# Pair products in eight pieces, a fourth score bank and a last tile in two halves, in a two-layer adaLN transformer kernel

## The chip, the cores and the metric

The kernel runs on the 8 cores of one Trainium2 chip. Two cores share a sample: each holds all 512 tokens of it for the keys and values, and puts out 256 of them. Nothing is sent from core to core. The metric is the device time of the slowest core, in microseconds.

## The reference

Four samples of 512 tokens and 512 columns pass two transformer layers. In each, six rows of modulation come from a product of a conditioning vector with a 512 x 3072 matrix. Cut to what matters:

```
mod = (silu(c) @ wmod).reshape(B, 6, 1, -1)        # one for each layer
sa, ca, ga, sb, cb, gb = the six rows              # ga, gb: kept away from 0 by 0.25, sign kept
h = layernorm(x) * (1 + ca) + sa;  x = x + ga * attention(h)
h = layernorm(x) * (1 + cb) + sb;  x = x + gb * ffn(h)
```

Layer 0's attention has 8 heads of 8 columns and no mask; its FFN is a 512 x 512 product plus low-rank experts (8 of rank 16) weighted by a router with top 8 of 15. Layer 1's attention is causal with 32 query heads and 8 key heads of 16 columns; its FFN is a 512 x 512 product plus 8 low-rank experts weighted by a softmax over products of two projections (wQK). All is float32.

## The kernel before, in words

The five engines run programs written out by hand; only semaphores order them. TensorE's program is the schedule: everything of the other engines is named after the bank "job" that TensorE fills (`filled`) or that a reader has drained (`drained`, `free`). There are eight PSUM banks: X0, X1, X2 for query-major scores, K0, K1, K2 for key-major scores, T for transposes and other short things, A for values. `job_table` counts, for each bank, which job comes when, so that a wait is a wait on a constant.

**Modulation.** The six rows of a layer are made in three pairs, numbered 0 to 2 for layer 0 and 3 to 5 for layer 1. A pair is a product of `silu` with four chunks of 128 rows of `wmod` (`mod_sum(n, cs)`, line 1158): four matmuls of 256 columns per chunk, in four column strips. ACT copies the sums out (`mod_rows`, lines 623 and 627). Pairs 1 and 4 are the gate rows: POOL bounds them (`bounded_gates`, lines 512 to 518). A row then goes to DRAM (`rows_out`, line 371) and back to all 128 partitions (`rows_to_all`, line 380), on SP's DMA queue or ACT's. With pair 1's rows POOL multiplies the output weights, the FFN weights and biases (line 522), splits the FFN weights into a high and a low part for TensorE's faster format (lines 529, 532), gates more, and splits the experts' matrix (lines 552, 554). Only behind that, in its program, stands the variance and the power for the second norm (`deviation`, lines 496, 498), without which DVE (`normed`, line 882) has no tile for TensorE's transposes (`turned(1, 0)`, line 1204).

SP's queue, behind the first loads: gate rows of pair 1 to all, `load_pair(3)`, the key and query weights of layer 1, rows of pair 2 to all, the value and output weights of layer 1. Each `rows_to_all` waits first for its row in DRAM.

**First attention.** It runs in 32 units, one for each head and tile of 128 keys. In unit u TensorE makes one key-major product (`key_major0`, line 1266, into a K bank; ACT makes the exponential, line 712), up to two query-major products ahead of time (`query_major0`, line 1248, into an X bank; DVE takes the row maxima, line 955), every fourth unit value products for two tiles (`values0`, line 1285), and what the table `BETWEEN0` names for this unit: `mx` turns maxima into rows (line 1256; waits for DVE's split, line 906), `pm` is a piece of pair 1, `ms` a whole pair, `pk` the transposes of the first strips (line 1295). `ROWS_OUT0` says behind which unit ACT issues which pair's row to DRAM. Pair 1 collects in bank A, which the value products then use; pair 2 in T.

**Layer 0 behind it.** The output projection (line 1379), then for each of four token tiles: transposes of the normed tile, base products in high and low parts (`base_high0`, lines 1394 and 1395, `base_low0`, line 1400), expert products (lines 1407 to 1411), the transposes of the weighted experts (`weighted_turned`, line 1447) and their products (`low_rank0`, line 1454).

**Second attention.** The same in 48 units, with causal masks: line 1572 with the mask product 1574, query-major line 1553, DVE line 1090, ACT line 813, values 1592, strips 1601, maxima 1561, and table `BETWEEN1`: `q` is half of a query projection (line 1502), `sk` and `sq` are stacks of keys and queries (lines 1208, 1211), `tr` turns divided values (line 1610). `DIVIDED1` says behind which query-major job DVE divides.

**The end.** Layer 1's FFN in the same parts, for two token tiles. The second tile's sum is y3.1: eight high products (1394, 1395), one of the experts (1696), four low ones (1400), 512 columns each. DVE then adds it in two halves of 256 columns (line 1140), and SP puts each out behind its sum (line 468).

Of the kernel before, what the change touches and what calls it, by code (L numbers as in the profile page):

```python
# [71 lines left out]
GATE_PAIRS = (1, 4)  # L72
PAIR_OF = {1: 2, 2: 3, 3: 5}

BETWEEN0 = [(3, "pm", 1, 0), (4, "pm", 1, 1), (6, "mx", 2), (9, "ms", 2),
            (14, "mx", 3), (22, "mx", 4), (23, "pk", 0)]
ROWS_OUT0 = {8: 1, 10: 2}
UNITS1 = KV * len(KM1)

BETWEEN1 = [(0, "q", 2, 0), (1, "mx", 0, 1), (1, "q", 2, 1), (2, "q", 3, 0), (3, "q", 3, 1), (4, "sk", 1, 2), (6, "sq", 2, 0), (8, "mx", 1, 0),  # L80
            (10, "mx", 1, 1), (12, "sq", 2, 1), (14, "sk", 1, 3), (16, "sq", 3, 0), (18, "mx", 2, 0), (20, "sq", 3, 1), (22, "mx", 2, 1),
            (25, "ms", 5), (28, "tr", 0), (30, "mx", 3, 0), (34, "mx", 3, 1), (38, "tr", 1), (45, "tr", 2)]


def job_table():

    table, jobs, reads_done = {}, {}, {}

    def add(job, bank, reads=1):
        n, r = jobs.get(bank, 0), reads_done.get(bank, 0)  # L90
        table[job] = (bank, n, r, r + reads)
        jobs[bank], reads_done[bank] = n + 1, r + reads

    add("ms0", "A"), add("mc0", "T", 2)
    for c, bank in enumerate(("X0", "X1", "X2", "K0")):
        add(f"t0.{c}", bank)
    add("qk0", "K1", 2), add("v0", "K2")
    add("sq0.0", "T", 2), add("sk0.0", "A", 4), add("sk0.1", "K0", 4), add("sq0.1", "A", 2), add("ms1", "A")
    for n in range(STEPS * 2 * TT):
        add(f"x0.{n}", f"X{n % 3}")  # L100
        add(f"e0.{n}", f"K{n % 3}")
    add("mx0.0", "T"), add("mx0.1", "T")
    for _, what, *which in BETWEEN0:
        if what == "ms":
            add(f"ms{which[0]}", "T")
        elif what != "pm":
            add(f"{what}0.{which[0]}", "T", 2 if what == "pk" else 1)
    add("pv0.0", "A"), add("pv0.1", "A")
    add("pk0.1", "T", 2), add("ms3", "K2")
    add("tr0.0", "X0"), add("tr0.1", "A")  # L110
    for q, bank in enumerate(("X1", "X2", "K0", "K1")):
        add(f"y0.{q}", bank, 2)
    for q in range(TT):
        add(f"h1.{q}", ("T", "K2")[q % 2], 2)
    add("ar0.0", "A", 2), add("ar0.1", "X0", 2)
    for q, bank in enumerate(("X1", "X2", "K0", "K1")):
        add(f"y1.{q}", bank)
    add("w1.0", "T"), add("w1.1", "K2")
    for q in range(TT):
        add(f"h2.{q}", ("T", "A")[q % 2])  # L120
    add("v1", "K0"), add("k1", "K2", 2), add("q1.0", "X1", 2), add("q1.1", "K1", 2)
    add("ms4", "X0")
    add("sk1.0", "X2", 2), add("sq1.0.0", "X0"), add("sq1.0.1", "A")
    add("sk1.1", "K2", 2), add("sq1.1.0", "A"), add("sq1.1.1", "K1")
    add("q1.2", "A", 2)
    for n in range(STEPS * len(QM1)):
        add(f"x1.{n}", f"X{(n + 1) % 3}", len(QM1[n % len(QM1)][2]))
        add(f"e1.{n}", f"K{n % 3}")
    add("mx1.0.0", "T")
    for _, what, *which in BETWEEN1:  # L130
        if what in ("mx", "sq"):
            add(f"{what}1.{which[0]}.{which[1]}", "T")
        elif what == "ms":
            add(f"ms{which[0]}", "T")
        elif what == "tr":
            add(f"tr1.{which[0]}", "T")
        elif what != "q":
            add(f"{what}{which[0]}.{which[1]}", "T", 2)
    add(f"tr1.{STEPS - 1}", "T")
    for kh in range(KV):  # L140
        add(f"pv1.{kh}", "A"), add(f"pk1.{kh}", "A", 2)
    add("y2.0", "X1", 2), add("y2.1", "X2", 2)
    add("h3.0", "K2", 2), add("h3.1", "A", 2)
    add("ar1", "X2"), add("s0", "T", 2), add("s1", "X0", 2)
    add("y3.0", "X1"), add("y3.1", "K0", 2), add("w3", "K1")
    return table


# [18 lines left out]
def build(nc, t):  # L167
    with ExitStack() as ctx:
# [217 lines left out]
        def _(sp):  # L386
# [75 lines left out]
            rows_out(sp, 5)  # L462
            rows_to_all(sp, 5)
            for u in range(UT):
                parts = column_parts(u)
                for i, part in enumerate(parts):
                    drained(sp, f"y3.{u}", len(parts) - 1 - i)
                    sp.dma_start(t["out"][u * P:(u + 1) * P, part], xq[:, u, part]).then_inc(ld["out"], 16)
            sp.wait_ge(ld["out"], 16 * (UT + 1))

# [147 lines left out]
        def _(act):  # L618
# [84 lines left out]
            for u in range(UNITS0):  # L703
# [11 lines left out]
                if u < 2:  # L715
                    filled(act, "sq0.1")
                    copy(QS0[0:STACK, 2 + u, :], "sq0.1", bank("sq0.1")[0:STACK, :])
                between(BETWEEN0, u, {"ms": mod_rows, "mx": maxima0, "pk": lambda g: None,
                                      "pm": lambda n, part: mod_rows(n) if part else None})
                if u in ROWS_OUT0:  # L720
                    rows_out(act, ROWS_OUT0[u])
                if u == 20:
# [112 lines left out]
        def _(dve):  # L835
# [299 lines left out]
                .then_inc(drain("w3"), 1)  # L1135
            for u in range(UT):
                dve.wait_ge(s_xb, TT + u + 1)
                filled(dve, f"y3.{u}")
                for part in column_parts(u):
                    dve.tensor_tensor(xq[:, u, part], xq[:, u, part], bank(f"y3.{u}")[:, part], ALU.add).then_inc(drain(f"y3.{u}"), 1)  # L1140

        @block.tensor
        def _(pe):
# [200 lines left out]
            for u in range(UNITS0):  # L1344
# [5 lines left out]
                if u >= 7 and u % 4 == 3:  # L1350
# [1 line left out]
                    values0(at // TT, at % TT)  # L1352
                    values0(at // TT, at % TT + 1)
                between(BETWEEN0, u, {"ms": mod_sums, "mx": maxima_turned0,
                                      "pm": lambda n, part: mod_sum(n, (2 * part, 2 * part + 1)),
                                      "pk": strips_turned0})
            for kt in range(2, TT):
                values0(STEPS - 1, kt)
# [110 lines left out]
            experts0(2)  # L1469
            base_high0(2, (2, 3))  # L1470
            experts0(3)
            weighted_turned(0)
            base_low0(2)
            low_rank0(0)
            base_high0(3, (0, 1, 2, 3))
            base_low0(3)
            weighted_turned(1)
            mod_sum(4, (0,))
# [203 lines left out]
                                   stop=(c == CH - 1 and k == 2))  # L1682
            mm.then_inc(fill("ar1"), 1)
            wide_low(bank("y3.0")[:, :], token_tile(0), h3L, w_hi, False)
            free(pe, "y3.1")
            wide_high(bank("y3.1")[:, :], token_tile(1), h3R, w_hi, w_lo, (0, 1))
            free(pe, "w3")
            pe.wait_ge(s_hw, 1)
            for at in range(UT):
                mm = pe.transpose(bank("w3")[:, at * P:(at + 1) * P], hw[:, at, :], ident[:, :])  # L1690
            mm.then_inc(fill("w3"), 1)
            wide_high(bank("y3.1")[:, :], token_tile(1), h3R, w_hi, w_lo, (2, 3))
            pe.wait_ge(s_wg, 2 * (CH + 1))
            drained(pe, "w3")
            pe.matmul(bank("y3.0")[:, :], hwT[:, 0, :], wB[:, :], start=False, stop=True).then_inc(fill("y3.0"), 1)
            pe.matmul(bank("y3.1")[:, :], hwT[:, 1, :], wB[:, :], start=False, stop=False)
            wide_low(bank("y3.1")[:, :], token_tile(1), h3L, w_hi, True).then_inc(fill("y3.1"), 1)


# [68 lines left out]
```

## Time and profile before

| | |
|---|---|
| median of 3 runs | 201.06 us (200.07 to 201.09) |
| the profiled execution's own time | 201.28 us |
| its span, slowest core (7) | 199.4 us |
| spans of cores 0 to 7 | 199.3, 197.1, 198.0, 197.6, 197.6, 199.2, 199.1, 199.4 us |
| mean granted clock, cores 0, 5, 6, 7 | 0.989, 0.991, 0.989, 0.991 |
| mean granted clock, cores 1 to 4 | 1.000 |
| busy shares, core 7 | TensorE 91%, VectorE 57%, ScalarE 47%, GpSimd 39% |

The profile follows one execution. Its span runs from the first to the last instruction; the 1.9 us beside it are the launch's. A row of the timeline has a start in us, a length in us (of all instructions merged in it), the engine, the line, out<-in, the number of instructions, and in brackets how long the engine stood idle before it and what ended that. PE is TensorE, DVE VectorE, ACT ScalarE, POOL GpSimd; ACTq and SPq are their DMA issues. Matmuls overlap their followers, so the length of a row reaches some way into the next one.

### The profile page before, as it was taken

The page shows a single profiled execution, that of the slowest core. Times are in us where ns is not written, and L with a number is a line of the kernel's source. Part 1 is how long each engine was busy: PE and PEld are TensorE (multiplying, and loading weights), DVE is VectorE, ACT ScalarE, POOL GpSimd, SP SyncE. Part 2 cuts the span into 40 slices and gives each one's busy share as a digit, 9 for nine tenths or more (in the row PEclk, how much of TensorE's full clock was granted, in tenths as well). Part 3 has the DMA queues.
Part 4 walks back from the last instruction along what each step waited for, and adds up shares of the span by engine and source line. Part 5 has one row for each costly group of instructions (what it writes and reads, how often), then busy time and mean ns, then how long its engine had stood idle before and what let it go on. Part 6 is the DMA issues. An engine that isn't in the chain of part 4 may idle for free. (4 is left out here: it accounts for less than half of the span.)

```text
span 199.4 us, 3754 instructions; the slowest of 8 cores (197.1 to 199.4 us)
## 1 busy us (share of the span) xinstructions
PE 182.0 (91%) x1378; PEld 124.9 (63%) x1378; DVE 114.2 (57%) x344; ACT 94.7 (47%) x184; POOL 78.7 (39%) x110
## 2 busy tenths in 40 slices
PE   3788999989989989999999899979999989999993
PEld 3646577455544358976598587657666666458871
DVE  0723179795840787589961794866774731155342
ACT  4914187646787243210213664846884767212210
POOL 7520000240699936204420000703999990316000
PEclk9996999999999999999999999999999999999999
DMA  6999699405999993591159400029300300000002
GB/s 146 267 290 324 212 288 322 137 12 120 329 330 209 194 232 124 121 260 40 56 109 274 148 0 0 3 58 217 99 0 2 91 17 3 0 0 3 0 0 105
DMA packets 13907, 25.64 MB, mean 129 GB/s; under 512 B 2029, under 2 KB 5121, under 8 KB 13890
## 3 DMA queue, kind: packets, MB, share of 16 engines
q1 hardware_dynamic: 13578, 25.39, 45.6%
q8 instruction: 11, 0.18, 0.4%
q10 hardware_dynamic: 312, 0.02, 0.1%
q14 instruction: 6, 0.05, 0.1%
HBM read 24.34 MB, written 0.54 MB: 125 GB/s over the span
## 5 line engine op out<-in xcount | busy, mean ns | idle before, releaser
L813 ACT ACTIVATE PR<-K 128x512 f32<-128x512 f32 (+2 forms) x48 | 23.5, 530 | 9.8 <-PE K L1574 9.5
L955 DVE TENSOR_REDUCE mpad<-X 128x1 f32<-128x512 f32 x32 | 20.3, 685 | 4.6 <-PE X L1248 4.5
L1090 DVE CUSTOM_DVE_ANT_0 war<-X,maskq 128x512 f32<-128x512 f32 (+3 forms) x32 | 15.0, 487 | 10.1 <-PE X L1553 10.1
L712 ACT ACTIVATE PR<-K 128x512 f32<-128x512 f32 x32 | 17.7, 601 | 6.3 <-PE K L1266 5.7
L1553 PE MATMUL X<-KS,QS 96*128 96x512 f32 (+2 forms) x48 | 19.2, 426 | 0.5 <-ACT KS L663 0.4
L1572 PE MATMUL K<-QS,KS 128*128 128x512 f32 (+2 forms) x48 | 19.2, 413 | 0.0
L1090 DVE CUSTOM_DVE_ANT_0 wqk<-X,maskq 128x512 f32<-128x512 f32 (+3 forms) x32 | 15.0, 489 | 3.4 <-PE X L1553 3.3
L1266 PE MATMUL K<-QS,KS 128*128 128x512 f32 x32 | 13.2, 442 | 0.6 <-ACT PR L712 0.6
L522 POOL TENSOR_TENSOR wbase<-wbase,gate 128x512 f32<-128x512 f32 x8 | 10.0, 1281 | 8.4 <-DMA gate<-mod_rows 8.4
L658 ACT ACTIVATE QS<-T 32x512 fp32r<-32x512 f32 (+1 forms) x17 | 10.1, 592 | 6.2 <-PE T L1561 3.6
L1248 PE MATMUL X<-KS,QS 96*128 96x512 f32 x32 | 12.2, 411 | 0.1
L1574 PE MATMUL K<-maskk,identb 128*128 128x128 bf16 (+1 forms) x48 | 11.9, 247 | 0.0
L1180 PE MATMUL K<-ident 128*128 128x128 f32 x44 | 8.7, 366 | 3.4 <-POOL mpad L486 3.4
L512 POOL TENSOR_SCALAR otok<-raw 128x256 f32<-128x256 f32 x1 | 1.1, 1097 | 27.2 <-ACT raw L627 27.2
L1180 PEld LDWEIGHTS K<-ident 128*128 128x128 f32 x44 | 7.9, 270 | 4.7 <-POOL mpad L486 3.4
L1592 PE MATMUL A<-PR,vals 128*32 128x256 f32 (+3 forms) x256 | 10.4, 302 | 0.5 <-ACT PR L813 0.3
L512 POOL TENSOR_SCALAR hT<-wv 128x256 f32<-128x256 f32 x1 | 1.1, 1082 | 23.2 <-PE A L1502 23.2
L1572 PEld LDWEIGHTS K<-QS,KS 128*128 128x128 f32 x48 | 9.1, 190 | 1.6 <-issue 0.6
L1592 PEld LDWEIGHTS A<-PR,vals 128*32 128x32 f32 x256 | 7.4, 109 | 4.3 <-DVE otok L977 1.7
L563 POOL TENSOR_TENSOR x<-x,gbias 128x512 f32<-128x512 f32 x4 | 5.2, 1290 | 12.4 <-DVE oT L1030 8.6
L532 POOL TENSOR_TENSOR w_lo<-wbase,w_hi 128x512 fp32r<-128x512 f32 x8 | 10.0, 1280 | 0.0
L1553 PEld LDWEIGHTS X<-KS,QS 96*128 96x128 f32 x48 | 8.9, 197 | 1.6 <-DVE mpad L1090 1.0
(286 smaller groups left out, 434.1 us busy)
## 6 DMA issues: line engine op xcount, KB each, us to landing
wmod<-in_wmod SPq DMA_DIRECT2D x10, 1024.0 KB, 10.9
wmod<-in_wmod SPq DMA_DIRECT2D x4, 512.0 KB, 8.8
wmod<-mod_rows SPq DMA_DIRECT2D x3, 512.0 KB, 5.7
x<-in_x SPq DMA_DIRECT2D x4, 256.0 KB, 3.8
wbase<-in_wbase SPq DMA_DIRECT2D x1, 1024.0 KB, 14.4
gate<-mod_rows SPq DMA_DIRECT2D x2, 512.0 KB, 6.4
wq<-in_wq SPq DMA_DIRECT2D x1, 1024.0 KB, 14.1
wo<-in_wo SPq DMA_DIRECT2D x4, 256.0 KB, 13.5
```

Of the source, the lines that this page charges most:

```text
L658: act.activation(dst, src, ACT.Copy).then_inc(drain(job), 1)
L712: act.activation(pr_slots[:, u % PR_SLOTS, :], bank(f"e0.{u}")[:, :], ACT.Exp).then_inc(drain(f"e0.{u}"), 1)
L813: act.activation(PR[:, kh % 2, o:o + w], bank(f"e1.{u}")[:, 0:w], ACT.Exp, scale=HD1 ** -0.5)\
L955: dve.tensor_reduce(maxima_of(s % 2, 0)[:, qt, k:k + 1], bank(job)[:, :], AX.X, ALU.max).then_inc(drain(job), 1)
L1090: dve.tensor_tensor_reduce(out=junk[n % 2][:, o:o + w], in0=bank(job)[:, o:o + w], in1=maskq[:, N - w:N], scale=1.0, scalar=-BIG, op0=ALU. ...
L1180: pe.matmul(bank(job)[:, 0:P], ident[:, :], ident[:, :], start=True, stop=True)
L1248: pe.matmul(bank(job)[:, :], QS0[0:STACK, h // 2, qt * P:(qt + 1) * P], KS[0:STACK, h, :], start=True, stop=True).then_inc(fill(job), 1)
L1266: pe.matmul(bank(job)[:, :], KS[:, h, kt * P:(kt + 1) * P], QS0[:, h // 2, :], start=True, stop=True)\
L1553: pe.matmul(bank(job)[:, 0:len(ks) * w].rearrange("p (k n) -> p k n", k=len(ks)), QS[0:STACK, g, pr, tq, :], KS[0:STACK, 2 * g + ks[0]:2 * ...
L1572: pe.matmul(dst, KS[:, kh, kt * P:(kt + 1) * P], QS[:, g, pr:pr + n_pr, kt:TT, :], start=True, stop=False)
L1574: pe.matmul(dst[:, :, 0, :], identb[:, :], maskk[:, None, :].to_broadcast([P, n_pr, 2 * OWN]), start=False, stop=True).then_inc(fill(job), 1)
L1592: mm = pe.matmul(dst, vals[:, at:at + STRIP], own, start=(kt == 0), stop=(kt == TT - 1))
```

## The change

It moves work on TensorE, and what follows from that on ACT and DVE; no sum is changed.

- Pair 1 is made in four pieces of one chunk, at units 3, 4, 5 and 6, instead of two of two chunks at 3 and 4; pair 2 in four at units 8, 9, 10 and 12, instead of whole at 9. ACT copies a pair out behind its last piece. The rows go to DRAM behind units 10 and 14 instead of 8 and 10. The strips' transposes move from unit 23 to 25.
- From unit 24 of the first attention, and from unit 36 of the second, key-major scores rotate over K0, K1, K2 and X0 instead of K0, K1, K2.
- In `BETWEEN1` one query half goes ahead of the second maxima, the query halves end a unit sooner, and most others stand one unit later; DVE's divisions stand two query-major jobs earlier.
- In layer 0's FFN the low products of tile 2 go ahead of the transposes of the weighted experts, and the product of experts for tiles 0 and 1 goes between the halves of tile 3's high products.
- The last tile is computed as two halves of 256 columns in two banks, y3.1 in K0 and y3.2 in K2; the first half is complete before the experts and low products of the second.

```diff
-BETWEEN0 = [(3, "pm", 1, 0), (4, "pm", 1, 1), (6, "mx", 2), (9, "ms", 2),
-            (14, "mx", 3), (22, "mx", 4), (23, "pk", 0)]
-ROWS_OUT0 = {8: 1, 10: 2}
+BETWEEN0 = [(3, "pm", 1, 0), (4, "pm", 1, 1), (5, "pm", 1, 2), (6, "mx", 2), (6, "pm", 1, 3), (8, "pm", 2, 0), (9, "pm", 2, 1), (10, "pm", 2, 2), (12, "pm", 2, 3),
+            (14, "mx", 3), (22, "mx", 4), (25, "pk", 0)]
+ROWS_OUT0 = {10: 1, 14: 2}
...
-BETWEEN1 = [(0, "q", 2, 0), (1, "mx", 0, 1), (1, "q", 2, 1), (2, "q", 3, 0), (3, "q", 3, 1), (4, "sk", 1, 2), (6, "sq", 2, 0), (8, "mx", 1, 0),
-            (10, "mx", 1, 1), (12, "sq", 2, 1), (14, "sk", 1, 3), (16, "sq", 3, 0), (18, "mx", 2, 0), (20, "sq", 3, 1), (22, "mx", 2, 1),
-            (25, "ms", 5), (28, "tr", 0), (30, "mx", 3, 0), (34, "mx", 3, 1), (38, "tr", 1), (45, "tr", 2)]
+BETWEEN1 = [(0, "q", 2, 0), (1, "q", 2, 1), (1, "mx", 0, 1), (1, "q", 3, 0), (2, "q", 3, 1), (5, "sk", 1, 2), (7, "sq", 2, 0), (9, "mx", 1, 0),
+            (11, "mx", 1, 1), (13, "sq", 2, 1), (15, "sk", 1, 3), (17, "sq", 3, 0), (19, "mx", 2, 0), (21, "sq", 3, 1), (23, "mx", 2, 1),
+            (25, "ms", 5), (28, "tr", 0), (31, "mx", 3, 0), (34, "mx", 3, 1), (38, "tr", 1), (45, "tr", 2)]
+
+def score_bank(n, alone):
+
+    return f"K{n % 3}" if n < alone else ("K0", "K1", "K2", "X0")[(n - alone) % 4]
...
-DIVIDED1 = [n for n in (ahead1(6 * kh + 10) for kh in range(KV)) if n < STEPS * len(QM1)]
+DIVIDED1 = [n - 2 for n in (ahead1(6 * kh + 10) for kh in range(KV)) if n < STEPS * len(QM1)]
...
-                                      "pm": lambda n, part: mod_rows(n) if part else None})
+                                      "pm": lambda n, part: mod_rows(n) if part == CH - 1 else None})
...
-                                      "pm": lambda n, part: mod_sum(n, (2 * part, 2 * part + 1)),
+                                      "pm": lambda n, part: mod_sum(n, (part,)),
...
             experts0(3)
+            base_low0(2)
             weighted_turned(0)
-            base_low0(2)
+            base_high0(3, (0, 1))
             low_rank0(0)
-            base_high0(3, (0, 1, 2, 3))
+            base_high0(3, (2, 3))
...
+            last = [(bank(f"y3.{1 + i}")[:, 0:HALF], part) for i, part in enumerate(column_parts(1))]
+            def last_high(cs):
+                for c in cs:
+                    for w in (w_hi, w_lo):
+                        for dst, part in last:
+                            pe.matmul(dst, h3R[:, c, token_tile(1)], w[:, c, part], start=(c == 0 and w is w_hi), stop=False)
...
-            pe.matmul(bank("y3.1")[:, :], hwT[:, 1, :], wB[:, :], start=False, stop=False)
-            wide_low(bank("y3.1")[:, :], token_tile(1), h3L, w_hi, True).then_inc(fill("y3.1"), 1)
+            for i, (dst, part) in enumerate(last):
+                pe.matmul(dst, hwT[:, 1, :], wB[:, part], start=False, stop=False)
+                for c in range(CH):
+                    mm = pe.matmul(dst, h3L[:, c, token_tile(1)], w_hi[:, c, part], start=False, stop=(c == CH - 1))
+                mm.then_inc(fill(f"y3.{1 + i}"), 1)
```

## Rows read from the trace of the kernel before

**Rows 1.** Timeline, POOL, from the gates to the first norm.

```profile
41.78 0.73 POOL L518 TENSOR_TENSOR raw<-raw,otok 128x256 f32<-128x256 f32 x1
51.48 1.29 POOL L522 TENSOR_TENSOR wo<-wo,gate 65x512 f32<-65x512 f32 x1 [8.97 <-DMA gate<-mod_rows]
...
68.17 1.43 POOL L554 TENSOR_TENSOR QS<-war,QS 128x576 fp32r<-128x576 f32 x1
69.56 0.18 POOL L496 TENSOR_TENSOR vareps<-mv,epscol 128x1 f32<-128x1 f32 x1
```

**Rows 2.** Timeline, core 7, where the second norm begins: DVE.

```profile
68.90 0.18 DVE L848 BATCH_NORM_AGGREGATE mv<-st 128x2 f32<-128x6 f32 x1
```

**Rows 3.** Timeline, the same place: PE.

```profile
71.38 0.63 PE L1204 MATMUL T<-ident,PR 128*128 128x128 f32 x4 [0.52 <-DVE PR L882]
...
87.37 0.44 PE L1447 MATMUL T<-ident,oT 128*128 128x128 f32 x2 [0.32 <-DVE oT L1030]
```

**Rows 4.** Timeline, POOL on core 1.

```profile
67.17 0.19 POOL L496 TENSOR_TENSOR vareps<-mv,epscol 128x1 f32<-128x1 f32 x1 [1.44 <-DVE mv L848]
```

**Rows 5.** Timeline, ACT and its DMA queue.

```profile
38.15 0.38 ACT L627 ACTIVATE raw<-A 128x256 f32<-128x256 f32 x1 [0.91 <-PE A L1158]
...
43.48 0.91 ACTq L371 DMA_DIRECT2D mod_rows<-raw  x1
```

**Rows 6.** Timeline, SP's DMA queue.

```profile
45.13 0.33 SPq L380 DMA_DIRECT2D gate<-mod_rows  x1
...
52.98 0.34 SPq L380 DMA_DIRECT2D wmod<-mod_rows  x1
```

**Rows 7.** Timeline, first attention, PE: start, us, instruction [idle before].

```profile
35.03 1.07 PE L1158 MATMUL A<-wmod,silu 128*32 128x256 f32 x16
...
40.64 0.66 PE L1256 MATMUL T<-ident,mpad 128*128 128x128 f32 x4 [0.60 <-DVE mpad L906]
...
44.08 1.93 PE L1158 MATMUL T<-wmod,silu 128*32 128x256 f32 x32
...
66.40 0.64 PE L1158 MATMUL K<-wmod,silu 128*32 128x256 f32 x8
```

**Rows 8.** Timeline, second attention: PE.

```profile
120.89 0.66 PE L1561 MATMUL T<-ident,mpad 128*128 128x128 f32 x4 [0.40 <-DVE mpad L906]
121.38 1.06 PE L1502 MATMUL A<-hT,wq 128*128 128x128 f32 x8
...
127.92 0.36 PE L1208 MATMUL T<-hTR,pick 128*96 128x256 f32 x1 [0.28 <-ACT KS L663]
...
134.10 0.66 PE L1561 MATMUL T<-ident,mpad 128*128 128x128 f32 x4 [1.01 <-DVE mpad L906]
134.51 0.36 PE L1572 MATMUL K<-QS,KS 128*128 128x256 f32 x1
...
135.07 0.39 PE L1572 MATMUL K<-QS,KS 128*128 128x512 f32 x1
```

**Rows 9.** The chain that ended last, in order of time.

```profile
188.20 0.92 PE X L1400 x4
189.12 1.43 PE X L1681 x12
```

**Rows 10.** DMA issues from 43 to 60 us: KB, us to landing.

```profile
wmod<-mod_rows SPq DMA_DIRECT2D x1, 512.0 KB, 12.5
```

**Rows 11.** Timeline, PE on core 0.

```profile
10.17 0.55 PE L1193 MATMUL X<-ident,PR 128*128 128x128 f32 x3 [2.03 <-ACT PR L680]
```

**Rows 12.** The same core by windows: PE busy, ..., granted clock, DMA.

```profile
10.00:12.00 2.00, 1.83 (x13) 0.75 (x13) 0.73 (x3) 1.53 (x3) 1.59 (x5) 0.65 1.02 307
12.00:14.00 2.00, 2.00 (x14) 1.32 (x14) 0.36 (x3) 0.00 (x0) 0.00 (x0) 0.50 0.96 300
```

**Rows 13.** Timeline, PE on core 2.

```profile
9.90 0.55 PE L1193 MATMUL X<-ident,PR 128*128 128x128 f32 x3 [1.49 <-ACT PR L680]
```

**Rows 14.** Timeline, the end: DVE.

```profile
196.35 0.75 DVE L1140 TENSOR_TENSOR xq<-xq,K 128x256 f32<-128x256 f32 x2 [1.10 <-PE K L1400]
```

More of the change, by code:

```diff
@@ L100, in job_table @@
         add(f"x0.{n}", f"X{n % 3}")
-        add(f"e0.{n}", f"K{n % 3}")
+    for n in range(STEPS * 2 * TT):
+        add(f"e0.{n}", score_bank(n, 24))
     add("mx0.0", "T"), add("mx0.1", "T")
@@ L105, in job_table @@
             add(f"ms{which[0]}", "T")
+        elif (what, *which) == ("pm", 2, 0):
+            add("ms2", "T")
         elif what != "pm":
@@ L127, in job_table @@
         add(f"x1.{n}", f"X{(n + 1) % 3}", len(QM1[n % len(QM1)][2]))
-        add(f"e1.{n}", f"K{n % 3}")
+    for n in range(UNITS1):
+        add(f"e1.{n}", score_bank(n, 36))
     add("mx1.0.0", "T")
@@ L144, in job_table @@
     add("ar1", "X2"), add("s0", "T", 2), add("s1", "X0", 2)
[L145 removed]
+    add("y3.0", "X1"), add("y3.1", "K0"), add("y3.2", "K2"), add("w3", "K1")
     return table
@@ L464, in _ @@
             for u in range(UT):
-                parts = column_parts(u)
-                for i, part in enumerate(parts):
-                    drained(sp, f"y3.{u}", len(parts) - 1 - i)
+                for i, part in enumerate(column_parts(u)):
+                    drained(sp, f"y3.{u + i}")
                     sp.dma_start(t["out"][u * P:(u + 1) * P, part], xq[:, u, part]).then_inc(ld["out"], 16)
@@ L1137, in _ @@
                 dve.wait_ge(s_xb, TT + u + 1)
-                filled(dve, f"y3.{u}")
-                for part in column_parts(u):
-                    dve.tensor_tensor(xq[:, u, part], xq[:, u, part], bank(f"y3.{u}")[:, part], ALU.add).then_inc(drain(f"y3.{u}"), 1)
+                for i, part in enumerate(column_parts(u)):
+                    job = f"y3.{u + i}"
+                    filled(dve, job)
+                    dve.tensor_tensor(xq[:, u, part], xq[:, u, part], bank(job)[:, 0:part.stop - part.start], ALU.add)\
+                        .then_inc(drain(job), 1)
         @block.tensor
@@ L1684, in _ @@
             wide_low(bank("y3.0")[:, :], token_tile(0), h3L, w_hi, False)
+            last = [(bank(f"y3.{1 + i}")[:, 0:HALF], part) for i, part in enumerate(column_parts(1))]
[4 more added lines that the diff above has]
+                            pe.matmul(dst, h3R[:, c, token_tile(1)], w[:, c, part], start=(c == 0 and w is w_hi), stop=False)
             free(pe, "y3.1")
-            wide_high(bank("y3.1")[:, :], token_tile(1), h3R, w_hi, w_lo, (0, 1))
+            free(pe, "y3.2")
+            last_high((0, 1))
             free(pe, "w3")
@@ L1691, in _ @@
             mm.then_inc(fill("w3"), 1)
-            wide_high(bank("y3.1")[:, :], token_tile(1), h3R, w_hi, w_lo, (2, 3))
+            last_high((2, 3))
             pe.wait_ge(s_wg, 2 * (CH + 1))
```

## The prediction, made before the change was run

> **What bounds the kernel now.** I read the page first, then the waits of every engine, then the timelines of the first attention, of the stretch behind it and of the end. As the table ahead says, the page has TensorE busy for 91% of the span. Behind the start-up it stands still only for short stretches, so the kernel is bound by TensorE's instruction order: work added to that order costs its full length unless it fills a stall, and a stall removed is a gain. The timelines then show where something else is about to take over. The reader is to see three places.
>
> First, POOL. It finishes the bounded gates at 41.78 + 0.73 = 42.51 us, stands still until the gate rows have come back from DRAM at 51.48, and then works without a gap until 69.60; its next instruction, the variance for the second norm, starts at 69.56 [rows 1]. The statistics that it needs were done at 68.90 + 0.18 = 69.08 [rows 2]. So on core 7 POOL is already late by half a microsecond, and TensorE feels it: 0.52 us of idle ahead of the transposes at 71.38, on DVE's normed tile, which waits for POOL's power [rows 3]. This chain has no slack left on the slow cores; on core 1 POOL idles 1.44 us at the same place [rows 4].
>
> Second, what starts that chain: ACT copies the sums of pair 1 at 38.15 and issues the rows to DRAM at 43.48 [rows 5]; SP issues the copy to all partitions at 45.13 [rows 6]; POOL starts at 51.48. From issue to POOL it is 8.0 us.
>
> Third, TensorE's stalls on DVE's maxima in both attentions [rows 7, 8].
>
> **The change part by part.**
>
> *Eight single pieces.* A piece of one chunk shows 0.64 us, of two 1.07, of four 1.93 [rows 7]: 0.43 a chunk and 0.21 a piece. Before there are three pieces (2 x 1.07 + 1.93 = 4.07), afterwards eight (8 x 0.64 = 5.12). That is +1.05 us by the pieces' own lengths; with about as much again where TensorE changes kind around five more pieces, +2.1 at most; I take 2.0. Against it: at unit 6 TensorE waits 0.60 us for the maxima [rows 7], because the second double piece held the score products back. With single pieces two chunks fewer stand ahead of them, so they come 2 x 0.43 = 0.86 us sooner, and the stall nearly goes. Pair 2 now holds bank T from unit 8 to 12; its next user is at 14: nothing. The end of this attention has short stalls on ACT too: one at the strips' transposes, moved from unit 23 to 25, and some at score banks, which the fourth bank relieves. I leave them unpriced, because POOL sets what follows: even if only the first stall went, the attention would end 2.1 - 0.6 = 1.5 us later, inside the 2.45 below; in my walk through the units it ends 0.3 later.
>
> *What the pieces move.* Pair 1 is now whole only at unit 6, behind the maxima. Unit 6's transposes come 0.86 sooner than 40.64, at about 39.8; they take 0.4 and the last piece behind them 0.64, with 0.3 to 0.4 for changes and ACT's start: ACT copies at about 41.2 instead of 38.15, 3.05 later. Queued behind this copy on ACT are its exponentials, and unit 7's value products need the bank that it frees: they come at about 41.8, the copy is done at 41.6, so nothing. POOL's gates are then ready at 42.51 + 3.05 = 45.56. The rows leave ACT behind unit 10 instead of 8. Two units of one key-major and one query-major product are 4 x 0.23 us (four products of 512 columns take 0.92 [rows 9]), with two single pieces (1.28 to 1.7) between: 2.2 to 2.6 us later than 43.48. I take 45.93, +2.45; the gates' own time sets the lower bound, 45.56 or +2.1. ACT therefore does not wait at unit 10. SP waits for this row write ahead of everything that it has queued: the gate copy, pair 3's weights, the key and query weights, then pair 2's rows. All go out 2.45 later together, so the gate copy meets the same traffic behind it as before, and I keep the 8.0 us: POOL starts at 53.9 instead of 51.48. Its 18.1 us of work (51.48 to 69.60 [rows 1]) has no hole in it, so the norm's power comes 2.45 us later, and with it the transposes at 71.38: **73.83**. TensorE, done with the projections at about 71.1, stands still for 2.7 us where it stood 0.52. All that follows is in TensorE's order and shifts by 2.45. This is the main term. The bounds are +2.1 and, if the pieces cost more at units 7 to 9, +3.3.
>
> The Trainium skill (DMA: Bandwidth & Descriptors, Anatomy of one DMA) gives one transfer a fixed cost of about 2 us, most of it the receipt of the write. The row write agrees: 43.48 to 45.13 is 1.65 us. The gate copy does not: 45.13 to 51.48 is 6.35. By the page's figure with its transfer time the pair would take some 5.2 us, an estimate, and POOL would start near 51.1 even after the change.
>
> *Pair 2's rows* leave at unit 14, some 4.4 us later. Their copy to all partitions went out at 52.98 and took 12.5 us [rows 6, 10], so landed at 65.5. Queued behind it are only the value and output weights of layer 1, not needed soon. Out at about 57.3 it finds less of the query weights ahead; by the same end of traffic it lands near 68.5, ahead of its use at 69.2 or, with POOL late, 73. I cost it at nothing; the cover is 0.7 us plus the 2.45 of POOL.
>
> *The clock.* On core 0 TensorE stood still 2.03 us before 10.17, and from 12 to 14 us its granted clock was 0.50, the 1.2 GHz level [rows 11, 12]; on core 2 it stood still 1.49 us [rows 13], and that core's mean clock over the span is 1.000 (the table ahead). A stall of 2.7 us lies beyond the one that was followed by a fall. The window from 10 to 12 has 0.65, that is 1.4 us at a half, and the next 2.0: the half clock held for 3.4 us, in which TensorE does 1.7 us of work. Behind 73.83 TensorE has projections and expert products queued without a gap, so nearly all of the 1.7 is lost. The bounds are 0 (no fall) and 1.8. The Trainium skill says of it (TensorE: Matmul & The Clock Gate, What's actually happening) that the default is the throttled state and activity releases it.
>
> *The layer-0 expert order.* The low products of tile 2 now stand ahead of the transposes that waited 0.32 us for DVE at 87.37 [rows 3]; they are 4 x 0.23 = 0.92 us of cover: -0.32. The first residual sum comes 0.8 us later but DVE is still busy with the router then: nothing.
>
> *The second attention.* The first maxima get one query half ahead of them (1.06 us), the stall of 0.40 goes; the stack at unit 6 moves behind the value block of unit 7, its 0.28 goes; the maxima at unit 10 move one unit on, and a unit is 0.56 (134.51 to 135.07), so of 1.01 the same 0.56 goes [rows 8]. Sum -1.24, bounds -0.6 and -1.7. New waits: the divisions stand two query-major jobs earlier, behind transposes that TensorE issues in the same unit; DVE has idle time there. Costed at nothing. The fourth bank in the second attention: TensorE waits for no score bank there, nothing. The projection weights and the second gates follow the same order, a little sooner: hidden under POOL's long lead.
>
> *The last tile.* Twelve matmuls of 256 columns take 1.43 us, 0.119 each, two for one of 0.23 [rows 9]: splitting costs 0.1 us over 13 extra matmuls at most. The gain: DVE's two half sums took 0.75 behind the last product [rows 14]; now the first runs under the second half's products and one of 0.42 is left: -0.33.
>
> **The sum.** Gate chain +2.45, clock +1.7, expert order -0.32, second attention -1.24, last tile -0.33: +2.26. The profiled execution, 201.28 us with a span of 199.4, becomes 203.5 with a span of 201.7. That execution lies 0.2 above the median of 201.06, so the median goes to 203.3.
>
> **The rivals.**
> 1. *Gate chain late, clock holds.* The same without 1.7: +0.56, 201.6. For it: the row at 1.49 us without a fall. Against it: the stall is longer than the 2.03 us that had one, and on core 7 the start-up shows that sums of shorter ones suffice (its mean clock is 0.991).
> 2. *Faster: the gate copy comes sooner.* The copy takes 6.35 us for 0.5 MB, much beyond the row write's 1.65, and in its new place it may find less traffic of the neighbouring cores; with 2 us or more off, POOL is ready when the statistics are, and only the gains stay, with the old stall of 0.52 partly gone: -1.9 + 0.3 = -1.6, 199.5. It decides from the point where the chain is late by less than 1.9 us, the sum of the gains, with no fall of the clock. Against it: SP's queue behind the copy is unchanged and all cores move alike. By the page's fixed cost this rival would hold.
> 3. *More goes late.* Pair 2's rows land behind 73.6, or the maxima and stacks, each a unit later, stall ACT's exponentials: 1 us more, 204.3.
> **How the numbers follow.** Forecast 0.58, rival 1 0.18, rival 2 0.13, rival 3 0.11. No change within 0.5% means within 1.0 us, which is also about what a measurement of this kernel can tell. Faster: rival 2, 0.13, and a little of rival 1: 0.15. Within: nearly all of rival 1 and the forecast's lower edge: 0.22. Slower: 0.63. The forecast's own range is 202.4 (chain +2.1, clock +1.2) to 204.3 (chain +3.3 and full clock loss). The range of all goes down into rivals 1 and 2, to 200.2, and up to 204.3.
>
> **What would show it.** In the profile afterwards: the rows of pair 1 leave ACT near 45.9 (48 or more: too low; below 45: wrong); POOL starts on the output weights near 53.9 and on the variance near 72.0 without a gap between; TensorE idles over 2 us on DVE's normed tile near 73.8; the granted clock falls to a half for the next 3 us or so; the stall on the maxima at unit 6 of the first attention is under 0.3, those of 0.40 and 0.28 in the second are gone, that of 1.01 is near 0.45; the last DVE sum starts 0.33 sooner against the last product. The prediction fails if POOL starts before 52 us, or if the stall does not move the clock.

## The result, and the profile after

The changed kernel took 204.56 us, the median of 4 runs (204.06 to 205.39), against 201.07 us for the kernel before on the same chip (200.07 to 201.78, 4 runs). The ratio is 1.018, with a 95% interval of 1.012 to 1.024: slower by 3.5 us. The prediction was 203.3 us, with 204.3 as its upper end; the result lies 0.26 us above that end. The direction was right, the size was not. Medians and ratios in this document are of executions in the faster of the chip's two states alone.

The profiled execution took 205.39 us, the most of the four, with a span of 203.5 us on its slowest core, 0. The page of that core, its slices of granted clock (40 of 5.1 us each), shows a place that the kernel before does not have:

```profile
PEclk9969999999999976999999999999999999999999
```

The fall at slice 3 is the start-up's. That at slices 15 and 16 is behind the first norm tile. The line numbers have moved by 8 to 11; L1214 is `turned`, L890 `normed`, L530 the product of weights and gates.

Timeline of core 0, the DMA issues and POOL, from the rows of pair 1 to the norm's power; they answer to [rows 1, 5, 6]:

```profile
46.50 1.05 ACTq L380 DMA_DIRECT2D mod_rows<-raw  x1
48.17 0.33 SPq L389 DMA_DIRECT2D gate<-mod_rows  x1
...
54.42 1.28 POOL L530 TENSOR_TENSOR wo<-wo,gate 65x512 f32<-65x512 f32 x1 [8.39 <-DMA gate<-mod_rows]
...
71.11 1.40 POOL L562 TENSOR_TENSOR QS<-war,QS 128x576 fp32r<-128x576 f32 x1
72.46 0.19 POOL L504 TENSOR_TENSOR vareps<-mv,epscol 128x1 f32<-128x1 f32 x1
```

The reader is to see the same chain as before, all of it later. From the row's issue to POOL's first product it is 54.42 - 46.50 = 7.92 us, against 8.0 before; from the variance to TensorE 74.29 - 72.46 = 1.83, against 1.82.

TensorE at the two first norm tiles, for [rows 3]; then the same core by windows (PE busy, PEld, DVE, ACT, POOL, granted clock, DMA share, GB/s):

```profile
74.29 1.09 PE L1214 MATMUL T<-ident,PR 128*128 128x128 f32 x4 [2.73 <-DVE PR L890]
...
80.30 0.62 PE L1214 MATMUL K<-ident,PR 128*128 128x128 f32 x4
```

```profile
72.00:74.00 2.00, 0.00 (x0) 0.00 (x0) 0.60 (x1) 0.20 (x1) 1.22 (x3) 0.88 1.06 243
74.00:76.00 2.00, 1.71 (x5) 1.25 (x6) 1.69 (x4) 0.58 (x2) 0.75 (x2) 0.50 1.03 315
76.00:78.00 2.00, 2.00 (x5) 1.21 (x4) 1.95 (x3) 0.50 (x2) 0.53 (x1) 0.50 0.29 100
78.00:80.00 2.00, 2.00 (x6) 1.52 (x6) 1.29 (x4) 0.00 (x0) 1.46 (x3) 0.50 0.51 196
80.00:82.00 2.00, 2.00 (x18) 1.80 (x17) 0.81 (x2) 1.05 (x2) 1.27 (x1) 0.92 0.17 70
```

The stall is 2.73 us. The clock falls while TensorE still waits and is at its 1.2 GHz level for 0.5 + 6.0 + 0.3 = 6.8 us. The two tiles' transposes are 6.01 us apart; before they were 3.33 apart (71.38 to 74.71 on core 7).

Read in the same way, the fall lasted 6.8 us on cores 0, 3 and 7 and 3.4 us on the other five. Core 5 had the shortest stall and fell all the same; its transposes and windows:

```profile
70.77 0.70 PE L1214 MATMUL T<-ident,PR 128*128 128x128 f32 x4 [1.16 <-DVE PR L890]
```

```profile
70.00:72.00 2.00, 1.23 (x5) 0.86 (x6) 1.93 (x4) 0.73 (x2) 0.39 (x2) 0.80 1.05 135
72.00:74.00 2.00, 2.00 (x5) 1.12 (x4) 2.00 (x4) 0.70 (x2) 0.78 (x2) 0.50 1.01 267
74.00:76.00 2.00, 2.00 (x12) 1.61 (x10) 1.30 (x4) 0.00 (x0) 1.55 (x3) 0.85 0.42 152
```

Three more places of core 0. TensorE in the first attention, for [rows 7], where the pieces stand:

```profile
34.12 0.66 PE L1266 MATMUL T<-ident,mpad 128*128 128x128 f32 x4 [0.18 <-DVE mpad L914]
34.54 0.71 PE L1258 MATMUL X<-KS,QS 96*128 96x512 f32 x2
35.18 0.64 PE L1168 MATMUL A<-wmod,silu 128*32 128x256 f32 x8
36.25 0.50 PE L1276 MATMUL K<-QS,KS 128*128 128x512 f32 x1 [0.43 <-ACT QS L666]
...
40.35 0.66 PE L1266 MATMUL T<-ident,mpad 128*128 128x128 f32 x4 [0.18 <-DVE mpad L914]
```

The stall on the maxima at unit 6 fell from 0.60 to 0.18, and a new one of 0.43 stands at unit 3: the single piece is too short to cover ACT's copy of the turned maxima. That is as long as the one chunk that was moved away, 0.43.

Timeline of the experts' stretch, ACT, DVE and the product that then waits:

```profile
93.26 0.19 DVE L1015 TENSOR_TENSOR lg<-lg,lmax 128x30 f32<-128x30 f32 x1
...
93.88 0.39 ACT L666 ACTIVATE oT<-T 128x256 f32<-128x256 f32 x1 [4.17 <-PE T L1457]
94.16 0.22 ACT L749 ACTIVATE lg<-lg 128x30 f32<-128x30 f32 x1
94.42 0.18 DVE L1022 TENSOR_REDUCE lsum<-lg 128x2 f32<-128x30 f32 x1 [0.96 <-ACT lg L749]
...
103.02 1.13 PE L1522 MATMUL K<-wv,hT 128*128 128x128 f32 x8 [0.92 <-DVE x L860]
```

The router's exponential (L749) has its input at 93.45, but in ACT's program it stands behind the copy of the turned experts' weights (L666), and this has to wait for transposes that the change put behind four low products. DVE waits 0.96 for it, and 9 us later TensorE waits 0.92 for the bank that DVE drains; before, that product waited 0.17.

Two waits of the second attention, for [rows 8], and DVE at the end, for [rows 14]:

```profile
120.00 0.86 PE L1564 MATMUL X<-KS,QS 96*128 96x512 f32 x2 [0.17 <-DVE mpad L1098]
133.60 0.38 PE L1564 MATMUL X<-KS,QS 96*128 96x256 f32 x1 [0.34 <-DVE mpad L1098]
```

The 0.17 is none of the three of [rows 8]; the same product waited 0.17 before. The 0.34 stands where 1.01 was; those of 0.40 and 0.28 are gone.

```profile
200.15 0.42 DVE L1149 TENSOR_TENSOR xq<-xq,K 128x256 f32<-128x256 f32 x1 [0.22 <-PE K L1719]
200.98 0.42 DVE L1149 TENSOR_TENSOR xq<-xq,K 128x256 f32<-128x256 f32 x1 [0.41 <-PE K L1719]
```

The two timelines can be cut at the same instructions, which gives a table by stage (us; core 7 before and core 0 after are the slowest, the bracket is the range over the cores):

| stage | before | after | difference |
|---|---|---|---|
| start to the first key-major product | 31.90 | 32.05 | +0.15 |
| first attention, to the second strips' transposes | 32.98 (32.95 to 32.99) | 33.54 (33.52 to 33.55) | +0.56 |
| to the transposes of norm tile 0 | 6.50 (6.26 to 6.58) | 8.70 (7.14 to 8.83) | +2.20 |
| norm tile 0 to norm tile 1 | 3.33 (3.33 to 3.34) | 6.01 (4.70 to 6.01) | +2.68 |
| tile 3 to the next layer's first value product | 14.23 (14.23 to 14.26) | 14.54 (14.53 to 14.54) | +0.31 |
| second attention with its output projection | 61.07 (61.02 to 61.07) | 59.87 (59.85 to 59.89) | -1.20 |
| last product's end to the span's end | 3.15 | 2.56 | -0.59 |

The rows not shown (tiles 1 to 3, the second layer's projections, its FFN) agree within 0.02. The sum is +4.1: 199.4 to 203.5. That is the slowest core of the slowest execution; between the medians it is +3.5.

### The profile page after: what moved, and what is told of

Its sections match the earlier page's. It is cut to its first block and busy times, and to the rows that moved or that the text cites. A ratio compares the mean times of both kernels' runs of the same rounds, so it can differ in the third digit from the quotient of the medians.

```text
span 203.5 us, 3783 instructions; the slowest of 8 cores (198.9 to 203.5 us)
## 1 busy us (share of the span) xinstructions
PE 186.5 (92%) x1392; PEld 127.5 (63%) x1392; DVE 114.8 (56%) x344; ACT 94.1 (46%) x184; POOL 78.7 (39%) x110
## 5 line engine op out<-in xcount | busy, mean ns | idle before, releaser
L821 ACT ACTIVATE PR<-K 128x512 f32<-128x512 f32 (+2 forms) x45 | 22.3, 536 | 4.2 <-PE K L1585 3.9
L720 ACT ACTIVATE PR<-K 128x512 f32<-128x512 f32 x30 | 16.9, 600 | 9.5 <-PE K L1276 9.2
L1583 PE MATMUL K<-QS,KS 128*128 128x512 f32 (+2 forms) x45 | 17.7, 406 | 0.0
L666 ACT ACTIVATE QS<-T 32x512 fp32r<-32x512 f32 (+1 forms) x17 | 10.1, 592 | 10.7 <-PE T L1572 5.8
L530 POOL TENSOR_TENSOR wbase<-wbase,gate 128x512 f32<-128x512 f32 x8 | 10.0, 1289 | 7.7 <-DMA gate<-mod_rows 7.7
L1585 PE MATMUL K<-maskk,identb 128*128 128x128 bf16 (+1 forms) x45 | 11.1, 248 | 0.0
L890 DVE SCALAR_TENSOR_TENSOR PR<-PR,rstd,wmod 128x512 f32<-128x512 f32 x10 | 7.5, 748 | 4.3 <-POOL rstd L506 4.3
L1276 PEld LDWEIGHTS K<-QS,KS 128*128 128x128 f32 x30 | 5.4, 188 | 7.1 <-issue 4.9
```

The costliest lines, as they stand in the source:

```text
L666: act.activation(dst, src, ACT.Copy).then_inc(drain(job), 1)
L720: act.activation(pr_slots[:, u % PR_SLOTS, :], bank(f"e0.{u}")[:, :], ACT.Exp).then_inc(drain(f"e0.{u}"), 1)
L821: act.activation(PR[:, kh % 2, o:o + w], bank(f"e1.{u}")[:, 0:w], ACT.Exp, scale=HD1 ** -0.5)\
L1276: pe.matmul(bank(job)[:, :], KS[:, h, kt * P:(kt + 1) * P], QS0[:, h // 2, :], start=True, stop=True)\
L1583: pe.matmul(dst, KS[:, kh, kt * P:(kt + 1) * P], QS[:, g, pr:pr + n_pr, kt:TT, :], start=True, stop=False)
L1585: pe.matmul(dst[:, :, 0, :], identb[:, :], maskk[:, None, :].to_broadcast([P, n_pr, 2 * OWN]), start=False, stop=True).then_inc(fill(job), 1)
```

## The experiments

Each ratio is to the kernel before, timed beside it (201.31 us for e1 to e4, 201.71 for f1 to f6, 201.05 for g1 and g2).

**e1: the pieces kept, the gates early.**

```diff
-BETWEEN0 = [(3, "pm", 1, 0), (4, "pm", 1, 1), (5, "pm", 1, 2), (6, "mx", 2), (6, "pm", 1, 3), ...
-ROWS_OUT0 = {10: 1, 14: 2}
+BETWEEN0 = [(3, "pm", 1, 0), (3, "pm", 1, 1), (4, "pm", 1, 2), (4, "pm", 1, 3), (6, "mx", 2), ...
+ROWS_OUT0 = {8: 1, 14: 2}
```

> The changed kernel with pair 1 whole at unit 4 again (two pieces at unit 3, two at 4) and its rows behind unit 8; pair 2 stays in four pieces, its rows behind 14, all else as changed. Theory (late gate rows, then the half clock): POOL starts on the output weights near 51.5 us of the slow cores, TensorE idles 0.3 to 0.6 us ahead of the transposes of the second norm's first tile instead of 2.7, the clock stays at 1.00 behind it; time 199.5 to 200. Rival (the pieces themselves and the new orders cost the time, the stall only shows it): four of the pieces and all orders are left, so 203 to 204.

Measured: 199.94 us, ratio 0.9934 (0.9914 to 0.9954). Its slowest core, 6:

```profile
71.49 0.63 PE L1214 MATMUL T<-ident,PR 128*128 128x128 f32 x4 [0.34 <-DVE PR L890]
```

The stage to norm tile 0 is back at 6.26 to 6.32 us, and the next at 3.33 or 3.34 on all cores. The attention takes 33.22 us instead of 33.54. From 204.56 to 199.94 us: but for these 0.32, the whole loss, and more, hangs on when pair 1 is ready and sent.

**e2: the kernel before, with only the rows sent later, pair 1's by two units and pair 2's by four.**

```diff
-ROWS_OUT0 = {8: 1, 10: 2}
+ROWS_OUT0 = {10: 1, 14: 2}
```

> The kernel before, with nothing changed but the rows of pairs 1 and 2 leaving behind units 10 and 14 instead of 8 and 10. Theory: issue 3.0 us later (46.5 instead of 43.5), TensorE idles about 3.3 us ahead of the second norm, its clock falls to a half behind it and costs 1.5 to 2.7 us more; time 205.5 to 206.5. Rival (TensorE's order costs the time, not the rows): the order is that of before, so 201.

Measured: 206.48 us, ratio 1.024 (1.020 to 1.028). Cores 3 and 2, TensorE at norm tile 0:

```profile
74.59 1.09 PE L1204 MATMUL T<-ident,PR 128*128 128x128 f32 x4 [3.46 <-DVE PR L882]
```

```profile
71.45 0.63 PE L1204 MATMUL T<-ident,PR 128*128 128x128 f32 x4 [1.81 <-DVE PR L882]
```

This edit alone, which touches no instruction of TensorE, makes more than the whole loss. The stalls are 2.64 to 3.56 us on seven cores, with 4.78 to 6.01 us to the next tile; on core 2 it is 1.81 with 3.33 us: no fall. The attention is 32.97 to 32.99 us there, as before, so the pieces have no part in it. Nor have pair 2's rows: what ends DVE's wait ahead of these transposes on cores 2 and 3 is POOL's power, and the variance ahead of it starts 1.83 us (core 3) and 1.82 us (core 2) before the transposes, as in the kernel before.

**e3: the changed kernel, with the clock kept.** Ten products of 128 columns, two instructions each, go to TensorE ahead of the wait.

```diff
+            keep_clock("h1.0", 10)
             turned(1, 0)
```

> The changed kernel with ten idle products (as the kernel has them elsewhere) on TensorE ahead of the transposes of the second norm's first tile, about 2.3 us of work that fills the stall. Theory: the stall is still there in the tile's lateness, but the granted clock stays at 1.00; from these transposes to the next tile's it is 3.3 us again instead of 4.8 to 6.0; time 202 to 203. If the clock were not what costs, or fell whatever TensorE does: 204.6.

Measured: 202.39 us, ratio 1.005 (1.0015 to 1.0084). Core 0, the products and the transposes behind them:

```profile
69.47 2.40 PE L1190 MATMUL T<-ident 128*128 128x128 f32 x20
71.99 0.63 PE L1214 MATMUL T<-ident,PR 128*128 128x128 f32 x4
```

In the profiled execution the granted clock is 1.000 on all eight cores and the next tile comes after 3.33 us on each, while the stage before it stays long, 8.15 to 8.90 us. So the clock's part comes off by itself: the profiled spans fall by 4.3 us, 203.5 to 199.2: 2.68 of it is the stage behind the stall and 1.86 the start-up, which had no fall in this execution (first key-major product at 30.19 on the slowest core, 2), less 0.20 by which the stage before is longer there. The start-up is no work of this edit. The medians fall by 2.17 us. The lateness of the gates is what stays.

**e4: the changed kernel, with POOL's power for norm tile 0 ahead of its split of the experts' matrix.**

```diff
+            deviation(1, 0)
             split_a(0, war[:, :, :])
...
-            deviation(1, 0)
             deviation(1, 1)
```

> The changed kernel with POOL making the variance and power of the first tile ahead of the split of the experts' matrix (2.1 us) instead of behind it. Theory: the first normed tile comes 2.1 us sooner, the stall is 0.3 to 0.8 us, the clock holds; time 199.5 to 200.5. Rival (the delay is made good by nothing, as all of POOL's work is needed anyway): the experts' products wait for the split instead, 203 or more.

Measured: 201.17 us, ratio 1.000 (0.9964 to 1.0035), above the 199.5 to 200.5 that were expected. Cores 2 and 7:

```profile
73.23 0.63 PE L1214 MATMUL T<-ident,PR 128*128 128x128 f32 x4 [1.94 <-DVE PR L890]
```

```profile
71.18 1.08 PE L1214 MATMUL T<-ident,PR 128*128 128x128 f32 x4 [1.38 <-DVE PR L890]
...
81.19 0.60 PE L1214 MATMUL T<-ident,PR 128*128 128x128 f32 x4
```

The stalls shrink to 0.50 to 1.94 us, and the loss is gone, without any transfer moved. But the expectation, 0.3 to 0.8 us and no fall, holds on three cores only, those where POOL now waits for DVE. On the other five POOL's chain still ends last, because the gates came late; core 2, POOL:

```profile
55.00 1.28 POOL L530 TENSOR_TENSOR wo<-wo,gate 65x512 f32<-65x512 f32 x1 [9.24 <-DMA gate<-mod_rows]
...
71.09 0.19 POOL L504 TENSOR_TENSOR vareps<-mv,epscol 128x1 f32<-128x1 f32 x1
```

Its rows had left at 46.23, so from issue to POOL it is 8.77 us there, against 6.17 to 6.34 us on the three cores. The pair of transposes shown is odd in another way: 1.94 us without a fall (3.33 us to the next tile), 1.38 with one (6.01).

**f1 and f2: e1, with the experts' order.** f1 puts the old order back; f2 keeps the new one and turns two things round in ACT's program; the cut shown is f2's.

```diff
+            router_exp(1)
             weighted_turned(0)
-            router_exp(1)
             weighted_turned(1)
```

> The kernel with the gates early (first experiment) and, besides, the expert order of layer 0 put back: weighted transposes, low products, low-rank products, all high products. Theory (the new order delays ACT's exponential of the router behind the turned weights, with it DVE's norm, and TensorE waits 0.95 us for a bank that DVE has to drain): from the last tile's transposes to the first value products of layer 1 it is 14.2 us again instead of 14.5, the stall of 0.95 goes, the old one of 0.3 comes back; 0.3 us faster than that kernel, 199.6. Rival (the order as predicted gains 0.3): 0.3 slower, 200.2.

> The kernel with the gates early, the new expert order kept, and only ACT's program changed: the router's second exponential ahead of the copy of the turned weights. Theory: DVE's chain begins 0.7 us sooner, the stall of 0.95 falls to 0.2 or so, the stretch is 13.8 to 13.9 us: both the 0.3 of the order and the delay are had; 199.3. Rival (DVE, not ACT, sets it, being busy with the router): no change, 14.5 and 199.9.

Measured: f1 200.29 us, ratio 0.9934 (0.9902 to 0.9966), stage behind tile 3 14.25 us (e1: 14.54). f2 198.72 us, ratio 0.9844 (0.9801 to 0.9887), the stage 13.87. Core 0 of f2:

```profile
86.16 0.23 ACT L749 ACTIVATE lg<-lg 128x30 f32<-128x30 f32 x1 [3.78 <-DVE lg L1015]
86.56 0.38 ACT L666 ACTIVATE oT<-T 128x256 f32<-128x256 f32 x1 [0.17 <-PE T L1457]
...
95.03 1.13 PE L1522 MATMUL K<-wv,hT 128*128 128x128 f32 x8 [0.28 <-DVE x L860]
```

By its stage f1 did what was expected; its time did not, as 200.29 us lies at the rival's 200.2 and its ratio is that of e1. A difference of 0.3 us is too small for the medians, so the stages decide. The order costs 0.3 us as it was written (14.54 against 14.25) and brings 0.38 with ACT's two instructions exchanged (13.87 against 14.25). The exchange was not run with the old order. In f1's trace it would have had little to give: TensorE waits 0.32 us for DVE's weighted experts and 0.17 for ACT's copy of the normed tile, and neither stands behind the router's second exponential. So the cover that was predicted is there, and it was lost to ACT's order.

**f3 and f6: no single pieces.** f3 is the kernel before with the second attention's table, the fourth bank, the halves of the last tile, the new order and ACT's exchange. f6 is f3 without the fourth bank:

```diff
-    return f"K{n % 3}" if n < alone else ("K0", "K1", "K2", "X0")[(n - alone) % 4]
+    return f"K{n % 3}"
```

> The kernel before with the second attention's table, the fourth bank, the last tile in halves, the new expert order and ACT's exponential first, but without the pieces: pair 1 in two doubles, pair 2 whole, rows behind units 8 and 10, strips at 23. Theory: first attention 33.0 us instead of 33.2, all gains kept: 1.2 + 0.6 + 0.3 or so under the kernel before, 199.0 to 199.2. Rival (the single pieces spread work well and pay here): 199.6 or more.

> The same as the last one with three score banks throughout instead of a fourth at the end of each attention. Expected by the prediction's view (TensorE hardly waits for score banks): the same time within 0.3 us; first attention 33.0 us, with two stalls of 0.28 on ACT in its last units, second 59.9 to 60.1. Rival (the fourth bank is what shortens the second attention): 60.5 or more and 0.6 us slower.

Measured: f3 200.92 us, ratio 0.9953 (0.9919 to 0.9987); f6 199.33 us, ratio 0.9896 (0.9853 to 0.994). f3, slowest core 6:

```profile
68.23 0.19 POOL L504 TENSOR_TENSOR vareps<-mv,epscol 128x1 f32<-128x1 f32 x1
...
70.07 1.09 PE L1214 MATMUL T<-ident,PR 128*128 128x128 f32 x4 [1.34 <-DVE PR L890]
...
80.06 0.60 PE L1214 MATMUL T<-ident,PR 128*128 128x128 f32 x4
```

The fourth bank shortens the first attention by 0.8 us (32.17 against 32.97; on core 6, which waited 0.49 us near the attention's start, it is 32.88). But POOL's chain ends when it ended before, so most of that returns as a stall, 0.30 to 1.46 us, and on cores 0, 6 and 7 the clock falls behind it, at 1.46, 1.34 and 1.36 us. Both expectations failed: f3 was to take 199.0 to 199.2 us and to be the best version, and f6 was to lie within 0.3 us of it; without the bank it is 0.6% better, though the two intervals just touch. In the second attention the bank brings 0.08 us (59.86 against 59.94).

f3 also prices the pieces, since e1 has the same bank and its attention is 33.22 against 32.17 us. Pair 1's pieces stand two and two in e1 and take 1.07 us a time, as in f3. So the 1.05 us are in the main pair 2's four pieces in place of one: 0.35 us for each of the three more, of which 0.21 is a piece's own length. The changed kernel, with pair 1 in four places, takes 0.32 us more than e1 (33.54), while the 0.42 us gained at unit 6 and the 0.43 lost at unit 3 cancel. All the pieces together cost 1.37 us, and the fourth bank gave 0.80 of it back.

**g1 and g2: POOL's power first**, as in e4, on f3 and on f2.

> f3_best (old pieces, rows behind unit 8, fourth bank, second-attention table, halves of the last tile, new expert order with ACT's exponential first) plus one thing: GpSimd makes the variance and power of the first norm tile before it splits the experts' matrix (1.4 us). Theory: the fourth bank's 0.8 us in the first attention was lost in f3_best because GpSimd's chain then ended last. Expected: first attention 32.2, stall before the first norm tile 0.2 to 0.5 on all cores, 3.33 us between the transposes of norm tiles 0 and 1 on all cores, ratio to the kernel before 0.983 to 0.988. Rival: the attention's sooner end was a chance of that run, or DVE's statistics are the next limit: stall over 0.9 stays, the clock falls on a core, ratio 0.99 to 0.995.

> f2_exp_first (the changed kernel with pair 1 complete at unit 4, rows behind unit 8, and ACT's exponential ahead of the turned weights) plus GpSimd's power ahead of its split. Its stall before the first norm tile was already 0.3, so the theory expects no more than 0.2 us from it: ratio 0.982 to 0.985. Rival: the split, now 0.2 us later, holds up the experts' products and costs 0.3 or more: ratio 0.986 or above.

Measured: g1 199.32 us, ratio 0.9891 (0.9839 to 0.9942); g2 199.47 us, ratio 0.9937 (0.9908 to 0.9966). Core 0 of g1:

```profile
66.50 0.19 POOL L504 TENSOR_TENSOR vareps<-mv,epscol 128x1 f32<-128x1 f32 x1 [2.81 <-DVE mv L856]
...
68.63 0.63 PE L1214 MATMUL T<-ident,PR 128*128 128x128 f32 x4 [0.50 <-DVE PR L890]
```

In g1 POOL now waits for DVE, the stall is 0.50 us on seven cores and 0.63 on one, the attention 32.17 to 32.49 us, and no clock falls there; six of the eight spans are 194.5 to 195.3 us. By stages the theory holds. By the ratio it came out a little beyond what it expected (0.983 to 0.988). In the profiled execution the slowest core is one with the half clock at the start-up: core 4 with 197.5 us, at 0.50 from 9.7 to 16.5 us. In g2 the stall went up from 0.30 to 0.50 us, since DVE's scaling took 1.06 us beside POOL's cast and split instead of 0.75. Core 0 of g2, DVE's scaling and POOL's cast and split:

```profile
68.50 0.66 POOL L560 CAST QS<-war 128x576 fp32r<-128x576 f32 x1
68.65 1.06 DVE L890 SCALAR_TENSOR_TENSOR PR<-PR,rstd,wmod 128x512 f32<-128x512 f32 x1 [0.22 <-POOL rstd L506]
69.24 1.75 POOL L562 TENSOR_TENSOR QS<-war,QS 128x576 fp32r<-128x576 f32 x1
```

By its number g2 falls to the rival (0.986 or above), but not by the rival's cause: from norm tile 0 to tile 3 the three steps are 3.33, 3.62 and 4.55 us, as in f2 (3.34, 3.62, 4.56), so the experts' products waited for nothing. Those 0.2 us don't account for a ratio 0.9% above that of f2 either; in g2's profiled execution three cores have a late start (first key-major product at 31.5 to 32.0 us, elsewhere about 30), in that of f2, its fastest execution, none. The rest stays open. Which of f2, f6 and g1 is best is not settled by these runs. All three beat the kernel before, by 1.0 to 1.6%.

## Why the prediction was right in direction and short in size

**The gate chain was right.** Predicted +2.45 us at the transposes of norm tile 0; measured from the attention's start it is +2.76 (0.56 + 2.20). The rows left at 46.50 instead of 45.9, the output weights began at 54.42 instead of 53.9, the variance at 72.46 instead of 72.0, the stall was 2.73 us at 74.29, where 2.7 at 73.83 stood. The eight microseconds from issue to use held on the slow cores, but they are no constant: 6.07 to 8.07 us over the cores before, 6.30 to 8.03 after, with core 5 at 6.30 and its stall at 1.16. What was missed is the 0.43 us stall at unit 3, which the two-chunk piece had covered: 2.45 + 0.43 is the 2.89 us by which the rows left later, counted from the attention's start (14.45 against 11.56 us on core 0). e1 and e2 show that this chain is the cause, from both sides. The attention ahead of it grew by 0.56 us where the walk had 0.3. The pieces' net price of 1.4, 2.0 less the stall of 0.6, met the measured 1.37 by luck: they cost less than 2.0, and the stall at unit 3 took back what unit 6 gave. The fourth bank's 0.80 had been left unpriced.

**The clock was the step that failed.** "The half clock held for 3.4 us, in which TensorE does 1.7 us of work", with bounds of 0 and 1.8, was read from one start-up [rows 12] and taken to be the length of every fall. On five of the eight cores it was: 3.4 us, and the stage grew by 1.37 to 1.50, below my value. On cores 0, 3 and 7 the fall lasted 6.8 us, twice the length that bounded the term, and the stage grew by 2.68, 2.30 and 2.68. The metric is the slowest core, and here that is one with the long fall; in e2's profile six of eight cores have it. That is 1.0 of the 1.7 us between the sum (+2.26) and the same terms measured (+3.96). Between the medians the forecast was short by 1.26 us only; the profiled execution was the slowest of the four.

**The experts' order had the wrong sign.** Predicted -0.32, measured +0.31: 0.63 of those 1.7 us. I followed TensorE and DVE's residual sum, but not ACT's queue, where the router's exponential stood behind the copy that was made to wait. f1 and f2 show it.

**The second attention was right** in its sum (-1.24, measured -1.20), its 1.01 us stall down to 0.34. The three stalls gave 1.35; others that were not forecast came and went behind them. **The last tile** gave more than predicted, -0.59 instead of -0.33: DVE ends 0.46 us behind the last product instead of 0.85, and the rest, some 0.2, is in the last transfers, which I had not priced. **Pair 2's rows** cost nothing, as said: norm tile 0 follows POOL's variance at the same 1.83 us.

**The rivals.** The first (clock holds, +0.56, 201.6) is nearly e3, which kept the clock: 202.4. The second needed a faster gate copy; it took 6.25 us on the slowest core against 6.35, and only core 5 had it in 4.63. The 2 us that stood behind this rival are, on their page of the Trainium skill (DMA: Bandwidth & Descriptors, Anatomy of one DMA), a fit for transfers that GpSimd issues; the gate copy is issued by SP. The third (more goes late, 204.3) had the right price by other means.

**The use of 1.49 and 2.03 us as a divide did not hold.** It gave the right answer at 2.73 us, but the runs had falls behind stalls of 1.16 (core 5 after), 1.34, 1.36, 1.38 and 1.46 us, and none behind 1.81 and 1.94. The trace of before had one too: on core 7, which has no stall above 1.30 us once its first products have run, the clock stood at 0.50 from 16.8 to 20.2 us. The Trainium skill (TensorE: Matmul & The Clock Gate, What's actually happening) has activity release the throttle; e3 agrees, where products without use kept the clock at 1.000. What decides between 1.16 and 1.94 us, and between a fall of 3.4 us and one of 6.8, stays open; I tested no mechanism for it.

## What to carry to other kernels

Ask of every moved piece when its result reaches another queue, not what it costs where it stands: eight pieces cost 1.4 us, the rows sent later cost 5 in e2. A gain upstream of a chain that ends last (the fourth bank in f3) comes back as a stall, so shorten that chain first. And where TensorE's order changes, walk through the programs of the engines that read its results as well: an instruction that is ready may stand behind one that you have just made late.

## What the runs showed of the hardware

- A fall of the clock behind norm tile 0 lasted 3.4 us or 6.8 us at the 1.2 GHz level, and cost 1.4 to 1.6 us or 2.1 to 3.1 (both stages up to norm tile 2 against the same stages at full clock). On core 6 of f3 it cost 3.0 us, over twice the stall of 1.34 us in front of it.
- The length of the stall alone did not tell whether it fell.
- DVE's scaling of 128 x 512 took 1.06 us in g2, where POOL's cast had just begun, and 0.75 in f2, where POOL had nothing in hand; POOL's split took 1.75 instead of 1.43. The Trainium skill (SBUF — State Buffer, SBUF: two separate sides) has whichever of the two starts first, a GpSimd instruction that reads SBUF or a VectorE one with two SBUF inputs, hold a shared pair of ports for its whole instruction; a scaling that began only when the cast was done, at 69.16, would have ended at 69.91, an estimate from these rows, and it ended at 69.71. So the trace agrees that one held up the other, but by 0.2 us less than for the whole instruction.
- Over the executions of one kernel the fastest core's span is far steadier than the slowest's: for the kernel before, 196.8 to 197.6 us against 198.3 to 200.8. In the profiled execution the four cores with a half clock at the start-up reach the first key-major product at 31.65 to 31.99 us, the others at 29.88 to 30.78; that alone can hide gains of 1 us in the metric.
